# The first weights' high part copied by ScalarE, and the second last group narrowed in the old form

## The diff under test

The copy of the high part of w1 for layers 1 to 5 moves from VectorE to ScalarE, behind the turned input of group 3 of each layer; VectorE waits for it and only subtracts. Group 22 (the second last) narrows with `narrow` into banks 6 and 7 instead of `narrow_wide`, and its sums are two additions instead of four, both made after the widening of group 23 has been let go. The counts of `s2_ok` that others wait for are lowered by two from there on.

```diff
 def with_features(i):
     if i == 4:
-        pe.wait_ge(s2_ok, NL * NG * 4 - 2)
+        pe.wait_ge(s2_ok, NL * NG * 4 - 4)
...
 # TensorE, group(l, u, first, last)
-    if before:
+    if before and ahead1:
         pe.wait_ge(s2_ok, n * 4 - 2)
     widen(l, n)
...
-    if not ahead1:
-        pe.wait_ge(s2_ok, n * 4)
+    if not ahead2:
+        pe.wait_ge(s2_ok, n * 4 if ahead1 else n * 4 - 2)
         narrow(l, n, 0)
     else:
         narrow_wide(l, n, 0)
...
-    if not ahead1:
+    if not ahead2:
         narrow(l, n, 1)
...
 # ScalarE, group, behind turned_a
+    if u == NG - 1 and not last:
+        act.wait_ge(w1_in, l * 16 + 32)
+        act.activation(w1h[:]..., w1r[:]..., ACT.Copy).then_inc(w1h_ok, 1)
...
 # VectorE, norm2
-    dve.wait_ge(s2_ok, n * 4 + 4)
+    dve.wait_ge(s2_ok, n * 4 + (2 if isinstance(n, int) and n == NL * NG - 2 else 4))
...
 # VectorE, group
     if before:
-        sum2_wide(n - 1, (u - 1) % 2, 1)
+        if ahead1:
+            sum2_wide(n - 1, (u - 1) % 2, 1)
+        else:
+            sum2(n - 1, (u - 1) % 2)
...
     if ahead1:
         low(at_evac, n + 5, aTr[:], aTh[:], aTl[:], at_ok)
+    if ahead2:
         sum2_wide(n, u % 2, 0)
     if u == NG - 1 and not last:
-        split(w1_in, l + 1, w1r, w1h, w1h_ok, w1l, w1_ok)
+        low(w1h_ok, l + 2, w1r[:], w1h[:], w1l[:], w1_ok)
...
-dve.wait_ge(s2_ok, n * 4 + 2)
+dve.wait_ge(s2_ok, n * 4)
```

More of the change, by code:

```diff
@@ L1311, in group @@
                     turned_a(l, u, n, 1)
+                if u == NG - 1 and not last:
+                    act.wait_ge(w1_in, l * 16 + 32)
+                    act.activation(w1h[:].rearrange("p a n -> p (a n)"), w1r[:].rearrange("p a n -> p (a n)"), ACT.Copy)\
+                        .then_inc(w1h_ok, 1)
                 if last and u == 3:
```

## The computation

```python
x = emb_table[source]
for i in range(n_blocks):                      # 6
    heads = jnp.einsum('bld,hkd->blhk', x, Wq[i]).reshape(Bx, L, Dm)
    z1 = heads @ Wo[i].T                       # Wq and Wo are folded into one 256 x 256 "mix"
    a1 = _layernorm(z1 + x, ln1_w[i], ln1_b[i])
    h = jax.nn.relu(a1 @ ff_w1[i].T + ff_b1[i])   # 256 -> 1024, "widen"
    z2 = h @ ff_w2[i].T + ff_b2[i]                # 1024 -> 256, "narrow"
    x = _layernorm(z2 + a1, ln2_w[i], ln2_b[i])
h = x
h = h + attention(layernorm(h)); h = h + experts(layernorm(h))
```

## Baseline

| | before |
|---|---|
| time, median of 3 | 1383.97 us |
| profiled execution | 1382.47 us, span 1380.9 us |
| PE, DVE, ACT busy | 98%, 79%, 55% of the span |
| granted TensorE clock | 0.993 |
| the six blocks | up to about 676 us |
| ScalarE's copy of the first layer's w1, 128x2048 (L1325) | 1.913 us |
| narrowing of one chunk and tile, start to start: 512 + 256 columns (L808, L809) | 0.35 us |
| the same in the old form: 3 x 256 columns (L755 to L757) | 0.36 us |

### Profiler output for the unedited kernel

How to read it: one execution, slowest core, us unless ns; L and a number is a source line. 1 busy time by engine, 2 the same in 40 slices (tenths; PEclk the granted TensorE clock), 3 DMA queues, 4 the chain that set the end, 5 groups by cost and what they waited for, 6 DMA issues and landing times.

```text
span 1380.9 us, 24284 instructions
## 1 busy us (share of the span) xinstructions
PE 1346.6 (98%) x7645; PEld 1184.5 (86%) x7646; DVE 1086.4 (79%) x2164; ACT 764.4 (55%) x1435; POOL 316.9 (23%) x386
## 2 busy tenths in 40 slices
PE   7999999999999999999999999999999999999996
PEld 6888888888888888888888778888888899999996
DVE  5788988978988988888888886877755378777884
ACT  4765776676667666765532665776742333333332
POOL 6000100110010001003168303334405312222222
PEclk9999999999999999999999999999999999999998
DMA  8513212222221312200122422000072677778883
GB/s 237 185 48 119 102 49 79 100 88 78 93 84 58 124 48 87 101 28 28 47 92 108 144 70 88 26 28 23 17 318 101 247 257 248 247 247 249 249 249 97
DMA packets 46404, 168.69 MB, mean 122 GB/s; under 512 B 7024, under 2 KB 26608, under 8 KB 37776
## 3 DMA queue, kind: packets, MB, share of 16 engines
q1 hardware_dynamic: 30048, 116.75, 23.3%
q0 software_dynamic: 16304, 51.28, 13.3%
HBM read 118.96 MB, written 41.17 MB: 116 GB/s over the span
## 4 chain that ended last, share of the span: by engine, by line
PE 88%; DVE 6%; ACT 3%; issue 2%; DMA 1%; POOL 0%; POOLq 0%; ACTq 0%; DVEq 0%
PE pair L808 11%; PE pair L755 10%; PE pair L757 10%; PE pair L756 10%; PE quad L755 7%; PE quad L757 7%; PE quad L756 7%; PE pair L809 5%; PE pair L999 4%; PE quad L790 2%; PE pair L964 2%; PE quad L1119 2%; PE quad L749 1%; PE quad L727 1%; PE quad L792 1%
## 5 line engine op out<-in xcount | busy, mean ns | idle before, releaser
L808 PE MATMUL pair<-w2p,hTh 128*128 128x512 f32 x736 | 263.0, 400 | 0.0
L809 PE MATMUL pair<-w2p,hTl 128*128 128x256 f32 x736 | 205.4, 279 | 0.0
L1671 DVE TENSOR_TENSOR hTl<-hTr,hTh 128x512 fp32r<-128x512 f32 x192 | 127.4, 685 | 52.9 <-ACT hTh L1227 52.9
L808 PEld LDWEIGHTS pair<-w2p,hTh 128*128 128x128 f32 x736 | 138.2, 188 | 30.7
L755 PE MATMUL pair<-aTh,w1h 128*128 128x512 f32 x384 | 150.5, 392 | 4.9 <-DVE w1l L1671 2.9
L757 PE MATMUL pair<-aTh,w1l 128*128 128x512 f32 x384 | 149.7, 390 | 0.0
L756 PE MATMUL pair<-aTl,w1h 128*128 128x512 f32 x384 | 149.4, 389 | 0.0
L1224 ACT ACTIVATE hTr<-pair,colv 128x512 f32<-128x512 f32 x192 | 131.9, 687 | 27.1 <-PE pair L757 25.6
L809 PEld LDWEIGHTS pair<-w2p,hTl 128*128 128x128 f32 x736 | 138.8, 189 | 0.0
L564 POOL DMA_DIRECT2D wg_hi<-ph x22 | 11.9, 542 | 518.7 <-DVE pl L1671 518.7
L1227 ACT ACTIVATE hTh<-hTr 128x512 fp32r<-128x512 f32 x192 | 121.4, 632 | 6.1
(11 more groups left out here) (343 smaller groups left out, 3699.0 us busy)
## 6 DMA issues: line engine op xcount, KB each, us to landing
lo<-wg_lo SPq DMA_DIRECT2D x38, 1408.0 KB, 5.7
px<-in_wgu POOLq DMA_DIRECT2D x22, 448.0 KB, 4.8
wg_hi<-ph POOLq DMA_DIRECT2D x22, 448.0 KB, 2.8
wg_lo<-pl POOLq DMA_DIRECT2D x22, 448.0 KB, 4.2
wgh<-wg_hi SPq DMA_DIRECT2D x7, 1408.0 KB, 14.6
w1r<-in_w1T SPq DMA_DIRECT2D x6, 1024.0 KB, 4.9
w2r<-in_w2T SPq DMA_DIRECT2D x6, 1024.0 KB, 4.9
slots_x<-zero POOLq DMA_DIRECT2D x40, 130.0 KB, 4.8
```

The costliest lines, as they stand in the source:

```text
L808: pe.matmul(pair[half][:, k, :], hTh[:, c, ts], w2p[:, :, c, :], start=(c == 0), stop=False, skip_group_check=True)
L809: mm = pe.matmul(pair[half][:, k, D:2 * D], hTl[:, c, ts], w2h[:, c, :], start=False, stop=(c == FC - 1), skip_group_check=True)
L1671: dve.tensor_tensor(part, whole, high_part, ALU.subtract).then_inc(ok, 1)
```

## Expected

TensorE was taken to bound the kernel, with only its few short waits to gain: 3.6 us at layer boundaries plus 1.2 at the second last group less 0.2 made 4.6, so 1384.0 - 4.6 = 1379.4 us, range 1376.8 to 1382.6.

## Measured

The kernel needs nearly the same time, 0.44% less.

The changed kernel takes 1375.96 us, median of 12 runs; the kernel before, run beside it, 1382.08 us, median of 12 (the 1383.97 us shown above were its first three). The ratio is 0.9956, 95% interval 0.9946 to 0.9967: 6.1 us faster, between 4.6 and 7.5. The spans of the two profiled executions are 1380.9 and 1374.9 us.

What follows compares the result with a forecast made beforehand.

Steps and rivals of the forecast that it cites:

- the starting point: Whole kernel: the time before the change, 1384.0 us, from which the forecast gain of 4.6 us was subtracted.
- ScalarE has room for the copy, and it is done before VectorE needs it: Layer boundaries: ScalarE's 1.91 us copy over near 569.5, VectorE free at 570.2, subtraction ending 572.5, ahead of mixing's end at 573.1.
- The delay that was feared: Five layer boundaries: weights land past 570.5, subtraction ends 0.4 us later at each, 1386 us; chance of slower 0.05.
- All of the wait should go: 5 x 0.7 = 3.6 us.: Five layer boundaries: TensorE's whole wait for the low part of the next first weights disappears, 3.6 us gained.
- The last widening waits for two additions only because of its bank: 1.1 to 1.2 us, less 0.2 for the old form: Second last group: other banks remove the last widening's 1.27 us wait, giving back 1.1 to 1.2 us, less 0.2.
- the old form: Second last group's narrowing: a chunk and tile issue in 0.36 us against 0.353, 0.2 us lost for 32.
- Two additions fewer on VectorE keep the gain alive behind the blocks: Last group into key phase: VectorE loses two additions, 1.4 us, and starts low parts earlier, which should keep the gain.
- the same sum: Whole kernel: gain of 3.6 + 1.2 - 0.2 = 4.6 us, all on TensorE's path.

## Afterwards

### Why the prediction was too low on the gain

The main cause of the gain is the one that was named. At five layer boundaries TensorE waited for VectorE to make the low part of the next first weights; with the high part copied by ScalarE it no longer waits. With that part of the change alone the kernel took 1377.17 us against 1381.52 (the kernel before, run beside it 28 times), and the trace shows 4.5 us less between the first widening matmul of layer 0 and that of layer 5, and 0.1 us less in the step behind it: 4.6 us. Narrowing the second last group into two other banks adds 1.2 us in the trace. The whole is 6.1 us (ratio 0.9956, interval 0.9946 to 0.9967).

The prediction said 4.6 us less and 1379.4 us, with 1376.8 as the lowest, and the time was 1375.96. Of the 3.4 us between 1379.4 and 1375.96, 1.9 lie in the starting point, 1.0 in the price of the five waits, 0.2 in that of the last group's wait, and 0.3 arose outside the stretch that the change acts on.

- **ScalarE has room for the copy, and it is done before VectorE needs it.** Right, to the tenth: in the changed kernel the copy takes 1.92 us and ends at 565.1, VectorE takes it up at 565.8 and ends at 568.1, and mixing gives way to widening 0.12 us after its last start. Counted back by the 4.4 us that this kernel is ahead there (the last narrowing matmul starts at 565.38 instead of 569.77), these are the 569.5, 570.2 and 572.5 that were forecast. The delay that was feared, of weights that land after ScalarE comes to the copy, did not come: none of the five copies waited for a load.
- **"All of the wait should go: 5 x 0.7 = 3.6 us."** This is the step that failed, by its size: it took the printed idle time for the whole cost of a wait. The wait went, but it had cost 4.6 us, about 0.92 each. The profile's idle time counts from the modelled end of the last matmul, 0.28 us after its start, where in a running stream the next one starts 0.12 us after it; so 0.16 us per gap were lost and not printed. And the first matmul after a gap holds the next one off for 0.33 us instead of 0.24. Rows of before show both:

```profile
244.90 0.28 PE L792 MATMUL quad<-mixp,xTl 128*128 128x256 f32 x1
...
245.92 0.49 PE L755 MATMUL pair<-aTh,w1h 128*128 128x512 f32 x1 [0.75 <-DVE w1l L1671]
246.25 0.39 PE L756 MATMUL pair<-aTl,w1h 128*128 128x512 f32 x1
```

  1.02 us from start to start where the changed kernel has 0.12, and 0.33 where it has 0.24: 0.99 us for a printed 0.75. Over the five boundaries, the distances from the last mixing matmul to the first widening one add up to 4.97 us before and 0.59 after, and the first steps of widening to 1.64 and 1.20. That is 4.8 us; of the 0.2 us between this and the 4.6 no cause was looked for. The page "TensorE: Matmul & The Clock Gate" of the Trainium skill, section "Step-by-step: what each phase is for", says that the drain of one matmul overlaps the fill of the next in a stream, and that an isolated one can't hide it. The 0.16 us are in line with it, though no run here separates the drain from other costs of a restart. The unprinted part doesn't grow with the wait: with 1.21 us of work more on VectorE at each boundary the printed idle time and the five distances both grew by 1.13 us each, and the first steps stayed at 0.31 to 0.35 us. (That kernel was 12.4 us slower in all, as the clock fell behind four of these longer waits.)
- **The last widening waits for two additions only because of its bank: 1.1 to 1.2 us, less 0.2 for the old form.** Right in mechanism, near in size. The distance from the last narrowing matmul to the first widening one fell from 1.54 to 0.20 us; with this part alone the stretch from the widening of the second last group to that of the last took 23.34 us instead of 24.57, 1.2 us net where 1.0 was forecast, again by what the printed 1.27 leaves out. Over the whole kernel this part alone can't be told from nothing (1380.84 against 1381.52, ratio 0.9996, interval 0.9985 to 1.0007).
- **Two additions fewer on VectorE keep the gain alive behind the blocks.** The gain stayed, but this was not shown to be the reason. From the last widening to the first matmul of the feature weights it is 16.8 us in both kernels. With the weights' copy moved alone, where VectorE still makes four additions and not two for that group, it is 16.8 us too, and from there to the second turning of the normed tiles 11.07 us, as before the change.
- **The load taken off VectorE at the boundaries made no gain of its own, but part of the gain needs it.** The prediction gave it no price. With 1.2 us of work put back on VectorE behind the subtraction the kernel took 1376.83 us (ratio 0.9969), which can't be told from the changed kernel by the times. In its trace VectorE came late for the second weights in four of five layers, TensorE waited about 0.3 us each time, and the way from the first widening to the first matmul of the feature weights took 1.6 us longer. Neither the kernel before nor the changed one has that wait.
- **The starting point.** 1384.0 us was the median of three runs; twelve give 1382.1, which accounts for 1.9 of the 3.4 us between 1379.4 and the measured time. The other 1.5 us is gain beyond the forecast. From 1382.1 us the same sum would have given 1377.5.

From the first widening to the first matmul of the feature weights it is 5.8 us less (635.34 us instead of 641.13). Of the rest of the measured 6.1 us no cause was shown: it is less than what the parts outside this stretch vary by, between kernels that are all but the same there. In six profiled executions the first widening began at 26.69 to 27.43 us, and from the first matmul of the feature weights to the end it took 711.3 to 714.1 us.

### What to carry to other kernels

Price a wait in a stream of matmuls by the distance between the starts on either side of it, against the same pair where nothing waits, and not by the idle time printed: here 0.75 us printed were 1.0 us. Where TensorE waits for two operations in a row on one engine, the first is worth moving to an engine that is free earlier, even if it is slower there (1.92 against 1.22 us), as long as it is done before the first engine comes to the second operation. Before work is added to an engine off the path, look for its next deadline: VectorE was done with the second weights only 0.37 us before TensorE used them.

### What the runs showed of the hardware that was not expected

- In the kernel before with 1.2 us of work added on VectorE at each boundary, TensorE waited 1.8 to 1.9 us between two busy stretches. At four of the five boundaries its clock then fell from 2.4 to 1.2 GHz, 0.6 to 1.5 us after the restart, and stayed there for 3.4 us (granted clock 0.50, steps of 0.43 us instead of 0.23), which cost about 1.6 us each time. Without the added work the waits at the same places are 0.6 to 0.8 us and the granted clock stayed at 1.00 behind all five, as it did behind waits of 1.27 and 1.46 us at the last group. So at four of five places the second microsecond of such a wait cost more than the first. Why the fourth boundary was spared, no run shows.
- The subtraction that makes the low part of the turned input took 1.23 us in 22 of the 24 groups and 2.65 and 2.55 us in the last two. Only in these two did GpSimd have arithmetic to do beside it, a multiplication (L584) and an addition (L586) into `hres`. Timeline of before:

```profile
619.93 1.22 DVE L1671 TENSOR_TENSOR xTl<-xTr,xTh 128x1024 fp32r<-128x1024 f32 x1
620.17 3.24 POOL L584 TENSOR_TENSOR hres<-tokens_mem,rowv 128x1024 f32<-128x1024 f32 x1 [17.15 <-DVE tokens_mem L1616]
621.85 2.65 DVE L1671 TENSOR_TENSOR aTl<-aTr,aTh 128x1024 fp32r<-128x1024 f32 x1 [0.70 <-ACT aTr L1235]
...
646.94 2.39 POOL L584 TENSOR_TENSOR hres<-tokens_mem,rowv 128x1024 f32<-128x1024 f32 x1 [16.88 <-DVE tokens_mem L1616]
647.87 2.55 DVE L1671 TENSOR_TENSOR aTl<-aTr,aTh 128x1024 fp32r<-128x1024 f32 x1 [1.08 <-ACT aTr L1235]
```

  Both times the subtraction ended 1.1 us after GpSimd's running operation did (623.41 and 649.33 us), as if it had been held back until then. The other way round, a VectorE subtraction that had started 0.24 us ahead of GpSimd's operation kept its 1.22 us, and GpSimd's took 3.24 us instead of 2.39. The page "GPSIMD Engine Reference" of the Trainium skill says, in the table of the section "Specifications", that GpSimd shares its SBUF interfaces with VectorE and contends with instructions that have two SBUF inputs, as these have; the trace fits it with 2.55 against 1.23 us. It was not tried alone.
- The two additions that held up the last widening wait behind that long subtraction. An estimate from the rows: at 1.23 us it would have let them end 1.3 us earlier, nearly all of the 1.4 us by which the distance ahead of that widening (1.54 us) exceeded an ordinary step. So keeping GpSimd out of the way there might have removed most of this wait too, with the narrowing left as it was. No run tried it.
